# A vision transformer layer with a mixture of experts: expert rows counted in halves of 64, four tiles that mix two experts, biases gathered by GpSimd

## The chip, the core and the metric

The kernel runs on one core of one Trainium2 chip. The metric is the device time of one execution in microseconds (us). Before the change the median of three runs is 222.78 us (222.33 to 223.65). The engines are TensorE (PE in the profile; its weight loads are PEld), VectorE (DVE), ScalarE (ACT), GpSimd (POOL) and SyncE (SP), which only issues transfers. Each has its own instruction stream and waits for the others by semaphores.

## What is computed

1152 tokens (32 images of 36 patches) of 256 numbers go through patch embedding, attention with a sigmoid in place of the softmax, a layer norm, a mixture of experts and a second layer norm. The change is in the mixture:

```python
scores = jax.nn.softmax(xf @ gate_w.T, axis=-1)          # 1152 x 8
_, idx = lax.top_k(scores + gate_b, 2)                   # two experts per token
w = jnp.take_along_axis(scores, idx, axis=-1)
# for each token and each of its two experts e:
h = silu((x @ w1[e] + b1[e]) * (x @ w3[e] + b3[e]))      # 256 -> 352
y += w[e] * (h @ w2[e] + b2[e])                          # 352 -> 256
z = _expert(xf, sw1, sb1, sw3, sb3, sw2, sb2)            # one shared expert for all tokens
out = layernorm(x + y + z)
```

All is float32. How many of the 2304 pairs of token and expert fall to each expert is known only while the kernel runs.

## The kernel before

**Routing.** The pairs are sorted by expert into tiles of 128 rows, each expert's rows rounded up to whole tiles. Whatever the counts, (2304 - 8)//128 + 8 = 25 tiles are enough, and the kernel always works R = 25. VectorE ranks the experts of each token, TensorE counts by matmuls with ones (`prefix_done`), `find_slots` turns counts into a slot for each pair, `positions` builds masks, TensorE turns these into lists of tokens by slot (`slot_tokens`), `find_tokens` writes `idx`, `find_experts` the expert of each tile (`eid`), `find_rows` the row where each result goes (`dest`). Between these the units of the shared expert run: `shared_up` and `shared_down` on TensorE, `shared_up1` and `shared_silu` on ScalarE, `shared_gate` and `keep_shared` on VectorE.

**Tiles of the experts.** For tile r GpSimd gathers 128 rows of tokens into `xg` (an indirect DMA), TensorE transposes them, ScalarE copies them to `xT` and rounds them to `x_hi`, VectorE keeps the rest `x_lo`. `up(r)` multiplies by w3 in float32 (two matmuls, which the profile shows as four records) and by w1 as three products of rounded halves (six records, with `w1_hi` and `w1_lo`, which the profile calls `w_hi`, `w_lo`). `gate(r)` on VectorE adds the two biases (L932), multiplies (L942), and ScalarE applies silu. TensorE transposes the result, `down(r)` multiplies by w2 with b2 as one more row, VectorE copies to `yb` (`keep_y`), and GpSimd scatters the rows to `y_rows` in memory. The weights of all eight experts stay on chip and are addressed by the number in `eid`, which each engine loads to a register.

**Order.** Everything is written out by hand. A step of TensorE is `up(r)`, transposes of tile r+1, transposes of the hidden rows of r-1, `down(r-2)`. Tiles 0 to 3 and the last stand by themselves, the 20 between are a loop on the chip whose body has two steps (L1426 for TensorE; VectorE and ScalarE have loops of two steps as well). GpSimd runs its queue in order and without a loop: gather of r, then scatter of r-5 (`LAG` = 5), where the gather waits for the transposes of r-2 and the scatter for `yb`. The biases b1 and b3 of all experts are copied to all 128 partitions by two transfers of SyncE (L430, `scratch`), before the routing. After the loop SyncE fetches the results in token order, and TensorE, VectorE and ScalarE sum and norm them.

## Time and profile before

| | |
|---|---|
| median of 3 runs | 222.78 us |
| profiled execution | 223.68 us, its span 221.9 us |
| PE busy | 207.5 us (93%), 1834 records |
| PEld busy | 166.3 us (75%) |
| DVE busy | 126.2 us (57%) |
| ACT busy | 106.4 us (48%) |
| POOL busy | 92.2 us (42%) |
| clock granted to TensorE, mean | 0.989 of full |
| chain that ended last | PE 68%, issue 9%, POOL 9%, DVE 7%, DMA 3% |

The routing lies at about 68 to 93 us, the tiles of the experts at 98 to 201 us, the last sums behind that. A busy share is an average over these stages; a row of a timeline gives the start of an instruction (or of several alike), its length, the engine, the line in the kernel and the shapes, and in brackets how long the engine was idle before it and what ended that. Matmul records overlap, so the distance of two starts is the measure of one, not its length.

### The profile page before, as it was taken

To read this page: it belongs to the slowest core of one execution; us is meant where nothing else is said; L and a number is where in the kernel's file an instruction comes from. 1 tells how busy PE (TensorE), PEld (TensorE's weight loads), DVE (VectorE), ACT (ScalarE), POOL (GpSimd) and SP (SyncE) were. 2 spreads that over 40 slices of the span, in tenths; PEclk is the share of its full clock that TensorE was granted. 3 is DMA by queue.
4 is the path that set the end of the run, shared out by engine and by line. 5 is a ranking of instruction groups with operands and counts; after the bars stand their busy time and mean duration, and the time that the engine had idled before them with its cause. 6 is when DMAs were issued, how large, how long until landed. Compare 5 with 4: busy or idle time off the path is not lost.

```text
span 221.9 us, 5675 instructions
## 1 busy us (share of the span) xinstructions
PE 207.5 (93%) x1834; PEld 166.3 (75%) x1835; DVE 126.2 (57%) x366; ACT 106.4 (48%) x241; POOL 92.2 (42%) x132
## 2 busy tenths in 40 slices
PE   8889989998999999999999999999999999999770
PEld 7889866776766557776888888888888888887550
DVE  2789445454448879745464654645646556341672
ACT  5857697665562533144673443444435444321041
POOL 7700297666671000322355444554554533331061
PEclk9999999999999999999999999999999999999995
DMA  6999736565448860100122222122122221012934
GB/s 185 357 372 369 245 85 183 140 173 154 133 135 278 277 242 0 47 27 24 47 74 72 71 58 81 50 71 71 49 69 71 61 81 47 24 70 75 324 124 146
DMA packets 20103, 28.63 MB, mean 129 GB/s; under 512 B 2002, under 2 KB 16563, under 8 KB 20083
## 3 DMA queue, kind: packets, MB, share of 16 engines
q1 hardware_dynamic: 17684, 21.82, 30.4%
q0 software_dynamic: 2400, 6.56, 9.6%
q8 instruction: 12, 0.20, 0.4%
q14 instruction: 7, 0.06, 0.1%
HBM read 22.74 MB, written 5.64 MB: 128 GB/s over the span
## 4 chain that ended last, share of the span: by engine, by line
PE 68%; issue 9%; POOL 9%; DVE 7%; DMA 3%; ACT 1%; SPq 0%; DVEq 0%; POOLq 0%
PE ps_hi L1271 15%; PE ps_lo L1239 13%; PE ps_lo L1297 6%; PE ps_lo L1249 4%; PE ps_hi L1316 4%; PE ps_lo L1243 4%; PE ps_lo L1245 4%; PE ps_hi L1258 4%; POOL w_lo L517 3%; PE ps_hi L1189 3%; PE ps_lo L1164 2%; PE ps_hi L1227 2%; DMA yg<-y_rows 2%; PE ps_hi L1174 2%; PE ps_hi L1215 2%
## 5 line engine op out<-in xcount | busy, mean ns | idle before, releaser
L537 POOL DMA_INDIRECT xg<-h_rows,idx x25 | 24.4, 975 | 57.8 <-PE ps_hi L1227 36.7
L932 DVE TENSOR_TENSOR work<-ps_lo,scratch 128x352 f32<-128x352 f32 x50 | 23.9, 520 | 42.2 <-PE ps_lo L1249 42.2
L1271 PE MATMUL ps_hi<-w2s,hidT 128*128 x150 | 36.4, 380 | 0.0
L545 POOL DMA_INDIRECT y_rows<-yb,dest x25 | 24.7, 986 | 25.6 <-DVE yb L949 25.6
L1239 PE MATMUL ps_lo<-w3s,xT 128*128 x100 | 33.8, 459 | 0.4 <-ACT xT L703 0.4
L1271 PEld LDWEIGHTS ps_hi<-w2s,hidT 128*128 128x128 f32 x150 | 26.8, 191 | 2.7
L703 ACT ACTIVATE xT<-ps_hi 128x256 f32<-128x256 f32 x25 | 9.6, 382 | 36.1 <-PE ps_hi L1227 36.1
L1297 PE MATMUL ps_lo<-h1T,sw 128*128 128x384 f32 (+1 forms) x72 | 25.5, 493 | 0.3 <-DVE work L960 0.3
L598 ACT ACTIVATE scratch<-ps_lo 36x576 f32<-36x576 f32 x32 | 20.6, 645 | 10.5 <-PE ps_lo L1164 10.0
L1239 PEld LDWEIGHTS ps_lo<-w3s,xT 128*128 128x128 f32 x100 | 18.7, 189 | 7.2 <-issue 0.6
L1243 PE MATMUL ps_lo<-w_lo,x_hi 128*128 x50 | 22.8, 457 | 0.0
L711 ACT ACTIVATE work<-work 128x352 f32<-128x352 f32 x25 | 12.4, 496 | 16.1 <-DVE work L942 16.1
L1297 PEld LDWEIGHTS ps_lo<-h1T,sw 128*128 128x128 f32 (+1 forms) x72 | 12.4, 181 | 8.4 <-issue 3.0
L1245 PE MATMUL ps_lo<-w_hi,x_hi 128*128 x50 | 16.0, 321 | 0.0
L517 POOL TENSOR_TENSOR w_lo<-w1s,w_hi 128x352 fp32r<-128x352 f32 x16 | 14.5, 939 | 0.1
L827 DVE TENSOR_TENSOR scratch<-ps_hi,small_t 128x128 f32<-128x128 f32 x32 | 7.7, 282 | 10.2 <-PE ps_hi L1174 10.2
L667 ACT ACTIVATE work<-ps_lo,small_t 128x384 f32<-128x384 f32 (+1 forms) x9 | 5.2, 578 | 17.2 <-PE ps_lo L1297 17.2
L942 DVE TENSOR_TENSOR work<-work 128x352 f32<-128x352 f32 x25 | 13.0, 519 | 0.2
L949 DVE COPY yb<-ps_hi 128x256 f32<-128x256 f32 x25 | 10.5, 422 | 3.4 <-PE ps_hi L1271 3.4
L1258 PE MATMUL ps_hi<-ident,work 128*128 128x128 f32 (+1 forms) x75 | 12.3, 273 | 0.0
L1189 PE MATMUL ps_hi<-scratch 128*32 128x72 f32 x512 | 11.4, 229 | 0.8 <-ACT scratch L598 0.6
L1249 PE MATMUL ps_lo<-w_hi,x_lo 128*128 x50 | 12.2, 325 | 0.0
(187 smaller groups left out, 413.6 us busy)
## 6 DMA issues: line engine op xcount, KB each, us to landing
w1s<-in_w SPq DMA_DIRECT2D x8, 352.0 KB, 9.1
w3s<-in_w SPq DMA_DIRECT2D x8, 352.0 KB
scratch<-in_b SPq DMA_DIRECT2D x2, 1408.0 KB, 9.0
yg<-y_rows SPq DMA_DIRECT2D x9, 256.0 KB, 5.3
w2s<-in_w SPq DMA_DIRECT2D x8, 256.0 KB
wp<-in_wp_T SPq DMA_DIRECT2D x2, 864.0 KB, 8.1
wp<-in_wp_T SPq DMA_DIRECT2D x6, 272.0 KB, 4.6
h_rows<-resid SPq DMA_DIRECT2D x9, 128.0 KB, 2.1
```

The costliest lines, as they stand in the source:

```text
L517: nc.gpsimd.tensor_tensor(w1_lo[:, at], w1s[:, at], w1_hi[:, at], ALU.subtract).then_inc(w1_lo_ready, 1)
L537: nc.gpsimd.indirect_dma_start(out=xg[:, r % 2, :], out_offset=None, in_=h1_dram, in_offset=bass.IndirectOffsetOnAxis(ap=idx[:, r:r + 1], ...
L545: nc.gpsimd.indirect_dma_start(out=y_dram, out_offset=bass.IndirectOffsetOnAxis(ap=dest[:, r:r + 1], axis=0), in_=yb[:, r % 2, :], in_offs ...
L598: nc.scalar.activation(att[u][keys, :, queries].rearrange("k (p x) q -> k p x q", p=PAIRS), ps_lo[keys, PAIRS * u:PAIRS * (u + 1), 0:C * H ...
L932: v.tensor_tensor(dst, ps_lo[:, u * 2 + i, 0:HID], b13[:, bass.ds(e * H2 + i * HID, HID)], ALU.add).then_inc(done, 1)
L1239: mm(ps_lo[:, u * 2 + 1, 0:HID], xT[:, u, c * P:(c + 1) * P], w3s[:, c, bass.ds(e * HID, HID)], start=(c == 0), stop=(c == C - 1))
L1243: mm(ps_lo[:, u * 2, 0:HID], x_hi[:, u, c * P:(c + 1) * P], w1_lo[:, bass.ds(e * C * HID + c * HID, HID)], start=(c == 0), stop=False)
L1245: mm(ps_lo[:, u * 2, 0:HID], x_hi[:, u, c * P:(c + 1) * P], w1_hi[:, bass.ds(e * C * HID + c * HID, HID)], start=False, stop=False)
L1249: last = mm(ps_lo[:, u * 2, 0:HID], x_lo[:, u, c * P:(c + 1) * P], w1_hi[:, bass.ds(e * C * HID + c * HID, HID)], start=False, stop=(c == ...
L1258: last = nc.tensor.transpose(ps_hi[0:m, 1, j * P:(j + 1) * P], hid[:, u, s:s + m], ident[:, :])
L1271: last = mm(routed_y_bank(r), hidT[0:m, u, j, :], w2s[0:m, j, bass.ds(e * D, D)], start=(j == 0), stop=(j == NHC - 1))
L1297: last = mm(ps_lo[0:rows, 2 * u + j, 0:GT], sw13[:, c, at:at + rows], h1T[:, c, g * GT:(g + 1) * GT], start=(c == 0), stop=(c == C - 1))
```

## The change

Each expert's rows are now rounded up to 64. The whole tiles of an expert are "pure"; a last piece of 64 rows, where an expert has one, is a half, and two halves of two experts share one "mixed" tile. R is ((2304 - 8)//64 + 8 + 1)//2 = 22: 18 pure tiles and four mixed ones, which stand at the fixed positions 5, 9, 13 and 17. `find_slots` and `find_experts` count both kinds; `eid` has the expert of the upper and of the lower 64 partitions.

TensorE's loop has a body of four steps. The second one has `up` on halves: the 64 columns of each expert are one matmul each with that expert's w3 and w1, w1 as it is in float32. The fourth one has `down` on halves for the same tile. The weights of the second expert of a mixed tile, and w1 of both, are brought by five transfers of SyncE to `mix_w1`, `mix_w3` and `mix_w2`: the first set once `eid` is there, the others once the last mixed tile has used the buffers. The rows of biases are no longer spread ahead of time; GpSimd gathers one row of b1 and b3 (704 numbers) for each of the 128 partitions of each tile to `bg`, by a third indirect DMA per tile.

```diff
-    R = (TOP * TOK - E) // P + E
+    HALF = P // 2
+    R = -(-((TOP * TOK - E) // HALF + E) // 2)
+    MIXES = E // 2
+    PURE = R - MIXES
+    LOOP0, BODY, MIX_AT = 4, 4, 1
+    LOOP1 = LOOP0 + BODY * MIXES
+    MIX_POS = [LOOP0 + BODY * i + MIX_AT for i in range(MIXES)]
...
         @block.sync
-            sp.wait_ge(av_done, NA)
-            for i, b in enumerate((b1, b3)):
-                sp.dma_start(b13[:, 0:E * H2].rearrange("p (e x) -> p e x", e=E)[:, :, i * HID:(i + 1) * HID],
-                             b.partition_broadcast(P)).then_inc(rbias_loaded, 16)
-
+            sp.wait_ge(eid_ready, 1)
+            sp.wait_ge(w1_lo_ready, C * E)
+            sp.wait_ge(weights_loaded, 16 * (3 * E + 1))
+            for i, n in enumerate(MIX_POS):
+                own = sp.value_load(eid[0:1, n:n + 1], min_val=0, max_val=E - 1)
+                e = sp.value_load(eid[HALF:HALF + 1, n:n + 1], min_val=0, max_val=E - 1)
+                if i:
+                    sp.wait_ge(mm1_done, MIX_POS[i - 1] + 1)
+                for at, w, x in ((mix_w1[:, 0], w1, own), (mix_w1[:, 1], w1, e), (mix_w3[:, :, :], w3, e)):
+                    sp.dma_start(at, w[bass.ds(x, 1)].rearrange("o (c p) n -> p (o c) n", p=P)).then_inc(mix_up_loaded, 16)
+                if i:
+                    sp.wait_ge(mm2_done, SF + MIX_POS[i - 1] + 1)
+                sp.dma_start(mix_w2[:, 0:NHC - 1, :], w2s[:, 0:NHC - 1, bass.ds(e * D, D)]).then_inc(mix_down_loaded, 16)
...
         @block.gpsimd
+            def gather_biases(r):
+                if r >= 2:
+                    pool.wait_ge(bg_loaded[r % 2], 16 * (r // 2))
+                    pool.wait_ge(up3_ready, r - 1)
+                nc.gpsimd.indirect_dma_start(
+                    out=bg[:, r % 2, :], out_offset=None, in_=b13,
+                    in_offset=bass.IndirectOffsetOnAxis(ap=eid[:, r:r + 1], axis=0),
+                ).then_inc(bg_loaded[r % 2], 16)
...
             for r in range(R + LAG):
-                if r < R:
+                if r == 0:
+                    gather(0)
+                    gather(1)
+                    pool.wait_ge(eid_ready, 1)
+                elif 2 <= r < R:
                     gather(r)
                 if r == LAG:
                     pool.wait_ge(dest_ready, 1)
                 if r >= LAG:
                     scatter(r - LAG)
+                if r < R:
+                    gather_biases(r)
...
         @block.vector
             def gate(r, u):
-                e = dve.value_load(eid[0:1, bass.ds(r, 1)], min_val=0, max_val=E - 1)
+                dve.wait_ge(bg_loaded[u], 16 * (r // 2 + 1) if isinstance(r, int) else (r - u + 2) * 8)
                 dve.wait_ge(mm1_done, r + 1)
...
-                    v.tensor_tensor(dst, ps_lo[:, u * 2 + i, 0:HID], b13[:, bass.ds(e * H2 + i * HID, HID)],
+                    v.tensor_tensor(dst, ps_lo[:, u * 2 + i, 0:HID], bg[:, u, i * HID:(i + 1) * HID],
                                     ALU.add).then_inc(done, 1)
...
         @block.tensor
-            def up(r, u):
+            def up(r, u, mixed=None):
...
+                if mixed is not None:
+                    pe.wait_ge(mix_up_loaded, mixed * 12)
+
+                def halves(bank, c, own, other):
+                    for at, w in ((0, own), (HALF, other)):
+                        last = mm(ps_lo[at:at + HALF, bank, 0:HID], xT[:, u, c * P + at:c * P + at + HALF], w,
+                                  start=(c == 0), stop=(c == C - 1))
+                    return last
+
+                if mixed is not None:
+                    for c in range(C):
+                        halves(u * 2 + 1, c, w3s[:, c, bass.ds(e * HID, HID)], mix_w3[:, c, :])
+                    for c in range(C):
+                        last = halves(u * 2, c, mix_w1[:, 0, c, :], mix_w1[:, 1, c, :])
+                    last.then_inc(mm1_done, 1)
+                    return
...
-            def down(r, u):
+            def down(r, u, mixed=None):
...
+                if mixed is not None:
+                    pe.wait_ge(mix_down_loaded, mixed * 8)
...
+                        mm(routed_y_bank(r)[0:HALF, :], hidT[0:m, u, j, 0:HALF], own, start=start, stop=stop)
+                        last = mm(routed_y_bank(r)[HALF:P, :], hidT[0:m, u, j, HALF:P], mix_w2[0:m, j, :],
+                                  start=start, stop=stop)
...
-            with pe.Fori(LOOP0, LOOP1 - 1, 2) as r:
-                step(r, 0)
-                step(r + 1, 1)
+            with pe.Fori(LOOP0, LOOP1 - BODY + 1, BODY) as r:
+                for k in range(BODY):
+                    step(r + k, k % 2, r if k == MIX_AT else None, r if k == MIX_AT + 2 else None)
```

The constants `tile_at` (the first slot of each tile) are now seven small instructions of VectorE instead of one, at 12 us. Three places in the order of instructions follow.

TensorE in the body of the loop, `up` of a tile, before (ISA and REGISTER_ALU rows work out addresses and waits):

```order
L1239 MATMUL ps_lo<-w3s,xT 128x352
L1239 ISA
L1239 MATMUL ps_lo<-w3s,xT 128x352
L1243 ISA
L1243 MATMUL ps_lo<-w_lo,x_hi 128x352
L1245 REGISTER_ALU
L1245 MATMUL ps_lo<-w_hi,x_hi 128x352
L1243 ISA
L1243 MATMUL ps_lo<-w_lo,x_hi 128x352
L1245 REGISTER_ALU
L1245 MATMUL ps_lo<-w_hi,x_hi 128x352
L1249 MATMUL ps_lo<-w_hi,x_lo 128x352 x2
```

and now, for the tile at the second place of the body (`mix_w` is the buffer of the second expert):

```order
L1303 REGISTER_ALU
L1307 ISA
L1307 MATMUL ps_lo<-w3s,xT 64x352
L1307 MATMUL ps_lo<-mix_w,xT 64x352
L1307 ISA
L1307 MATMUL ps_lo<-w3s,xT 64x352
L1307 MATMUL ps_lo<-mix_w,xT 64x352 x5
L1287 REGISTER_ALU
```

Of the eight products of a tile, two in float32 with w3 and six rounded ones with w1, the first w3 product is cut off above; now there are eight float32 products of 64 rows each, and the `x_hi` and `x_lo` of such a tile are not read.

VectorE at the head of `find_slots`, which all of the routing waits for, before:

```order
L976 TENSOR_SCALAR count_i<-ps_hi 128x8
L977 TENSOR_SCALAR room<-count_i 128x8
L978 TENSOR_TENSOR cmp_c<-room,tri_i 128x64
L980 TENSOR_REDUCE sstart<-cmp_c 128x8
L981 TENSOR_TENSOR place<-ps_hi,sstart 128x72
L983 TENSOR_TENSOR tmp<-hot,place 128x144
```

and now (`tables` is the scratch that `cmp_c` and the masks lie in):

```order
L1031 TENSOR_SCALAR room<-count_i 128x8
L1032 TENSOR_SCALAR room<-count_i 128x8
L1033 TENSOR_TENSOR tables<-room,tri_i 128x128
L1035 TENSOR_REDUCE sstart<-tables 128x16
L1037 TENSOR_TENSOR tend<-sstart,room 128x16
L1038 TENSOR_SCALAR mixed_at<-tend 128x1
L1039 SCALAR_TENSOR_TENSOR jump<-sstart,mixed_at,tend 128x8
L1041 TENSOR_TENSOR tables<-ps_hi,room 128x72
L1043 TENSOR_TENSOR place<-ps_hi,sstart 128x72
L1045 TENSOR_TENSOR tables<-tables,jump 128x72
L1047 TENSOR_TENSOR place<-place,tables 128x72
L1048 TENSOR_TENSOR tmp<-hot,place 128x144
```

Between the sums of rooms (`sstart`) and `place` there are four instructions and behind it two more; one more makes the second `room`.

GpSimd's indirect DMAs from the first tile on, before (`xg` gathers, `y_rows` scatters):

```order
L537 DMA xg<-h_rows,idx 128x256 x6
L545 DMA y_rows<-yb,dest 5504x256
L537 DMA xg<-h_rows,idx 128x256
L545 DMA y_rows<-yb,dest 5504x256
L537 DMA xg<-h_rows,idx 128x256
```

and now:

```order
L566 DMA xg<-h_rows,idx 128x256 x2
L576 DMA bg<-in_b,eid 128x704 x2
L566 DMA xg<-h_rows,idx 128x256
L576 DMA bg<-in_b,eid 128x704
L566 DMA xg<-h_rows,idx 128x256
L576 DMA bg<-in_b,eid 128x704
L566 DMA xg<-h_rows,idx 128x256
L576 DMA bg<-in_b,eid 128x704
L566 DMA xg<-h_rows,idx 128x256
L584 DMA y_rows<-yb,dest 5120x256
L576 DMA bg<-in_b,eid 128x704
L566 DMA xg<-h_rows,idx 128x256
```

The gathers of biases (`bg`) stand behind each gather of tokens, and each is ahead of the next tile's gather of tokens; only gathers 0 and 1 come before any of them.

## Rows read from the trace of the kernel before

**Rows 1.** Busy times by window: length, PE, PEld, DVE, ACT, POOL, clock, DMA, GB/s
```profile
140.00:150.00 10.00, 10.00 (x53) 8.36 (x52) 5.04 (x12) 3.95 (x11) 5.08 (x6) 1.00 0.21 66
```

**Rows 2.** Timeline of TensorE, one step: start, length, engine, line, operation
```profile
107.98 1.35 PE L1239 MATMUL ps_lo<-w3s,xT 128*128 x4
108.89 0.59 PE L1243 MATMUL ps_lo<-w_lo,x_hi 128*128 x1
109.32 0.32 PE L1245 MATMUL ps_lo<-w_hi,x_hi 128*128 x1
...
110.13 0.38 PE L1227 MATMUL ps_hi<-ident,xg 128*128 128x128 f32 x2
110.35 0.49 PE L1258 MATMUL ps_hi<-ident,work 128*128 128x128 f32 x3
110.67 1.46 PE L1271 MATMUL ps_hi<-w2s,hidT 128*128 x6
111.97 0.76 PE L1239 MATMUL ps_lo<-w3s,xT 128*128 x2
```

**Rows 3.** Timeline of TensorE in an attention tile
```profile
51.45 0.44 PE L1174 MATMUL ps_hi<-ident,hT_all 128*128 128x128 f32 x2
51.82 0.71 PE L1189 MATMUL ps_hi<-scratch 128*32 128x72 f32 x32
```

**Rows 4.** Timeline of the routing, and of VectorE behind the constants
```profile
80.47 0.22 DVE L980 TENSOR_REDUCE sstart<-cmp_c 128x8 f32<-128x64 f32 x1
80.72 0.23 DVE L981 TENSOR_TENSOR place<-ps_hi,sstart 128x72 f32<-128x72 f32 x1
...
83.70 0.61 DVE L960 SCALAR_TENSOR_TENSOR work<-ps_lo,small_t,work 128x384 f32<-128x384 f32 x1
...
84.23 3.01 DVE L1008 TENSOR_SCALAR scratch<-iota_b,lo_f 128x128 bf16<-128x128 bf16 x18
...
84.66 2.34 PEld L1297 LDWEIGHTS ps_lo<-h1T,sw 128*128 128x128 f32 x8
...
90.86 0.18 DVE L1003 CAST eid<-eid_c 128x25 int32<-128x25 f32 x1
...
15.48 2.03 DVE L772 TENSOR_TENSOR first_lo<-wp,first_hi 128x864 fp32r<-128x864 f32 x2 [0.74 <-ACT first_hi L638]
```

**Rows 5.** Timeline of GpSimd, VectorE, SyncE; landing of gathers
```profile
110.44 0.96 DVE L932 TENSOR_TENSOR work<-ps_lo,scratch 128x352 f32<-128x352 f32 x2 [1.83 <-PE ps_lo L1249]
...
111.28 0.97 POOL L537 DMA_INDIRECT xg<-h_rows,idx  x1 [0.87 <-PE ps_hi L1227]
...
196.53 0.97 POOL L545 DMA_INDIRECT y_rows<-yb,dest  x1 [2.81 <-DVE yb L949]
197.83 0.97 POOL L545 DMA_INDIRECT y_rows<-yb,dest  x1 [0.33 <-DVE yb L949]
...
62.51 0.37 SPq L402 DMA_DIRECT2D w3s<-in_w  x1
65.49 0.37 SPq L405 DMA_DIRECT2D w2s<-in_w  x1
...
DMA to landing us min/median/max: 2.7/3.0/3.6
```

**Rows 6.** Timeline of the first tiles: gate of tile 0, transposes of tile 3
```profile
100.80 0.96 DVE L932 TENSOR_TENSOR work<-ps_lo,scratch 128x352 f32<-128x352 f32 x2 [0.99 <-PE ps_lo L1249]
...
106.13 0.38 PE L1227 MATMUL ps_hi<-ident,xg 128*128 128x128 f32 x2
```

**Rows 7.** Page: instruction counts, code queue; DMA queues 96 to 116, 112 to 196
```profile
PE 207.5 (93%) x1834; PEld 166.3 (75%) x1835; DVE 126.2 (57%) x366; ACT 106.4 (48%) x241; POOL 92.2 (42%) x132
...
q8 instruction: 12, 0.20, 0.4%
...
q8 instruction: 2, 0.03, 0.8%
...
q14 instruction: 1, 0.01, 0.0%
```

More of the change, by code:

```diff
@@ L16, with vit_layer @@
 MASKED = -1e30
-def vit_layer(nc, wp_T, small, w1, b1, w3, b3, w2, b2, sw1, sw3, sw2, sb2, out):
+def vit_layer(nc, wp_T, small, w1, w3, b13, w2, b2, sw1, sw3, sw2, sb2, out):
     K_IN = wp_T.shape[0]
@@ L50, in vit_layer @@
     DT = 3
-    R = (TOP * TOK - E) // P + E
+    HALF = P // 2
[5 more added lines that the diff above has]
+    MIX_POS = [LOOP0 + BODY * i + MIX_AT for i in range(MIXES)]
+    PURE_POS = [n for n in range(R) if n not in MIX_POS]
+    SLOT = [PURE + MIX_POS.index(n) if n in MIX_POS else PURE_POS.index(n) for n in range(R)]
     MIXED = (0, 1, 4)
@@ L205, in vit_layer @@
         count_i = sb("count_i", [P, E], I32)
-        room = sb("room", [P, E], I32)
-        cmp_c = sb("cmp_c", [P, E, E])
-        sstart = sb("sstart", [P, E])
-        tend = sb("tend", [P, E])
+        room = sb("room", [P, 2, E], I32)
+        cmp_c = route_f(2 * E * E).rearrange("p (i e j) -> p i e j", i=2, e=E)
+        sstart = sb("sstart", [P, 2, E])
+        tend = sb("tend", [P, 2, E])
+        mixed_at = sb("mixed_at", [P, 1])
+        jump = sb("jump", [P, E])
+        over = route_f(NT * E).rearrange("p (t e) -> p t e", e=E)
         slot_f = sb("slot_f", [P, TOP, NT])
@@ L256, in vit_layer @@
         ones_ready = sem("ones_ready")
-        rbias_loaded = sem("rbias_loaded")
+        bg_loaded = [sem(f"bg_loaded{i}") for i in range(2)]
+        mix_up_loaded = sem("mix_up_loaded")
+        mix_down_loaded = sem("mix_down_loaded")
         pool_chain = sem("pool_chain")
@@ new lines, in find_slots @@
+                link(v.scalar_tensor_tensor(out=jump[:, :], in0=sstart[:, 1, :], scalar=mixed_at[:, :],
+                                            in1=tend[:, 0, :], op0=ALU.add, op1=ALU.subtract))
+                v.tensor_tensor(over[:, :, :], before_own, room[:, 0, :].unsqueeze(1).broadcast_to([P, NT, E]),
+                                ALU.is_ge)
+                link(v.tensor_tensor(place[:, :, :], before_own,
+                                     sstart[:, 0, :].unsqueeze(1).broadcast_to([P, NT, E]), ALU.add))
@@ L983, in find_slots @@
+                link(v.tensor_tensor(over[:, :, :], over[:, :, :],
+                                     jump[:, :].unsqueeze(1).broadcast_to([P, NT, E]), ALU.mult))
+                link(v.tensor_tensor(place[:, :, :], place[:, :, :], over[:, :, :], ALU.add))
                 link(v.tensor_tensor(tmp[:, :, :, :], hot[:, :, :, :],
```

87 lines of the change are left out of this document (54 added, 33 removed).

## The prediction, as it was made before the change was timed

> **What bounds the kernel now.** I read the busy times by window first. From 140 to 150 us TensorE (PE) is busy for all 10.00 us, VectorE for half of that and GpSimd (POOL) for 5.08 us [rows 1]; the other windows between 110 and 200 us look the same, so while tiles of tokens go through the experts nothing but TensorE's own work sets the pace. The reader should then look at one step in the timeline of TensorE [rows 2]: the matmuls with w3 begin at 107.98 us and those of the next tile at 111.97 us, so a step is 3.99 us, and it has no idle mark. Its parts, from start to start: 0.91 us to the first product with w1 and 1.24 us on to the transpose (2.15 together), 0.22 us and 0.32 us for the two groups of transposes, 1.30 us for the down projection. A step that is left out is therefore worth its whole 3.99 us, and an instruction that is put on TensorE there costs all of itself. What stands behind the loop (the last gathers of results, the norm) is left as it is.
>
> **Steps saved.** R falls from 25 to 22: 3 x 3.99 = 12.0 us less.
>
> **The four mixed tiles, on TensorE.** Both halves of a mixed tile need their own weights, and w1 is used as plain float32 there in place of three rounded products. The four records of w3 take 1.18 us (0.295 each: four of them show 1.35 us and two 0.76, and (1.35 - 0.76)/2 = 0.295 [rows 2]); the six short w1 products take 2.15 - 1.18 = 0.97 us, 0.16 each. A mixed tile has four float32 matmuls for w3 and four for w1, each on half of the rows, and each is two records: 16 in all. If the two halves run beside each other they take 8 x 0.295 = 2.36 us, 0.21 more than now; one after the other 4.72 us, 2.57 more. The down projection is 6 records of 0.216 us now (1.30), 12 on halves: nothing more if side by side, 1.30 more if not. The nearest row is the attention product: 32 records of 72 columns on 32 columns of the array take 0.71 us in all [rows 3]. By the w3 records (0.295/352 per column) one takes 0.060 us, so 32 in a row would be 1.93 us: four run at once. Those products stand in the program as the halves do, one part of the array after the other. I take side by side. Changing the shape costs a little: two transposes start 0.11 us apart (0.22/2 [rows 2]), and the first attention product starts 0.20 us behind the second transpose (51.45 + 0.17 to 51.82, where 0.44 - 0.27 is the distance of the two [rows 3]), so 0.09 us is lost per change of shape. A mixed tile has four changes (into and out of up and down): 0.37 us. Together 0.58 us a tile, **2.3 us for four**; up to 17.0 us for four (4 x (3.87 + 0.37)) if the halves do not overlap.
>
> **Routing.** find_slots gets seven instructions more on VectorE. Five wait for the one before them, as those at 80.47 and 80.72 us do, 0.25 us apart [rows 4]; two (the second room, the comparison) wait for nothing and take about half: 5 x 0.25 + 2 x 0.12 = 1.5 us, and 0.1 us for tables twice as wide; three shorter masks (22 columns for 25) give back 0.2. What follows is 1.4 us later. First comes shared_gate(4), done at 83.70 + 0.61 = 84.31 us; TensorE loads the weights of the unit that waits for it at 84.66 us [rows 4]. There is 0.25 us of room, then TensorE waits: 1.15 us. The position masks (from 84.23, 3.01 us) come 1.4 us later as well, which the same delay of slot_tokens covers, but the expert numbers (last instruction 90.86 us [rows 4]) and the additions behind them are on VectorE 1.4 to 1.8 us later, and TensorE waits for those additions. I take **1.4 us**, bounds 0.8 and 2.0. The seven constants worked out at 12 us instead of one add 0.65 us to VectorE, which then idles 0.74 us for ScalarE anyway [rows 4]: nothing.
>
> **GpSimd's queue.** Each tile now has a third indirect DMA, 128 rows of 2,816 bytes, in a queue that runs in order. Issued back to back one such DMA takes 1.30 us (196.53 to 197.83, of which 0.97 are busy [rows 5]). No row has longer rows of data. Its price lies between 0.97 us (same 128 rows) and 2.67 us (by bytes, 0.97 x 2.75); on the SyncE queue a load of 352 KB and one of 256 KB both take 0.37 us to issue [rows 5], and I take 1.0 us. Then GpSimd needs 3 x 1.3 = 3.9 us of a step of 3.99: just enough. The new wait for the gate of tile r-2 stands ahead of the gather of tile r+1. In steady state, with up(r-2) starting at 0: its additions end at 110.44 + 0.96 - 107.98 = 3.4 us [rows 2, 5], GpSimd answers a release 0.77 us later (transposes end at 110.51, gather at 111.28 [rows 2, 5]), the bias DMA starts at 4.2, the gather at 5.5 and lands 3.0 us on [rows 5], 8.5; TensorE transposes that tile at 8.0 + 2.15 = 10.1. There are 1.6 us of room. At the beginning there are fewer: the gate of tile 0 ends at 101.76 + 1.4 = 103.2 us, bias(2) starts at 103.9, gather(3) at 105.2, landed at 108.2, where TensorE wants it at 106.13 + 1.4 = 107.5 [rows 6]: **0.7 us** once, bounds 0 and 1.5. The scatters keep their lag of five tiles, and VectorE loses a register load, which is off the path.
>
> The Trainium skill, "DMA: Bandwidth & Descriptors", section "Anatomy of one DMA — SWDGE (gpsimd) path", calls the cost of making descriptors small and says many can be emitted before it shows, and gives 2.0 us plus bytes/436e3 for a whole DMA; as an estimate from that page the 360 KB of biases would land 2.8 us after issue. The trace has 3.0 us for the 131 KB of tokens, so I would expect some 3.5 us.
>
> **SyncE's loads.** For each mixed tile five transfers bring 1.4 MB, four times, while gathers land. They are asked for a whole loop body (16 us) ahead. They can only slow gathers beside them, which have 1.6 us to spare. **0.5 us** in all, bounds 0 and 3. The bias broadcast that goes (2.8 MB before the routing) had nothing waiting.
>
> **Sum.** -12.0 + 2.3 + 1.4 + 0.7 + 0.5 = -7.1 us. The profiled execution took 223.68 us, so 216.6; the median of the runs is 0.9 us below it, so 215.7 us. The forecast's own range is 213.2 to 218.0 (all low bounds: -9.6; halves whose records overlap only in pairs, one record late at each end: 4 x 0.51 = 2.0 more).
>
> **Rival A, code of the loop.** TensorE's loop body is written for four tiles instead of two. Twelve pieces of code of 16 KB were brought to TensorE; two of them between 96 and 116 us, and none while the loop ran from 112 to 196 us, where the one piece is of another queue [rows 7]. So a body of two tiles stays where it is. The page counts 1,834 matmul and 1,835 weight records; 18 tiles of 42 records each were repeats of the loop, so the program has some 2,900 of them, which with registers and waits is about 250 instructions to a piece. The new body has 96 matmul and 96 weight records (3 pure ups of 10, one of 16, 20 transposes, 3 pure downs of 6, one of 12) and, by the share of the others, 60 to 85 registers and waits: more than a piece. If the piece with the beginning is gone at the jump back, it is fetched again, three times in four rounds. The nearest price is a DMA's 2.7 us from issue to landing at the least [rows 5], less the matmuls already queued, about 1.3 us (the down projection): 1.4 us x 3 = 4.2 us, so 219.9 us. For it: the body must cross a border. Against it: nothing in this trace jumps back over one.
>
> The Trainium skill, "Runtime: NRT & Kernel Launch", section "Instruction fetch mechanics", speaks for this rival: a taken branch whose target is not in the current window of two pages has to wait for a fetch, and pages are 16 KiB of 256 instructions. It also gives TensorE a larger instruction memory than the other engines, which speaks against it. Its sum would be the 219.9 us above if the first sentence holds and 215.7 if the second does.
>
> **Rival B, GpSimd becomes the bound (slower).** If the bias DMA costs 2.67 us of GpSimd's time, a step of GpSimd is 1.3 + 1.3 + 3.0 = 5.6 us against 3.99. Over 20 tiles that is 32 us, less the 1.6 us of room: 215.7 + 30 = 246 us. It turns the gain into a loss once a step is longer by (7.1 + 1.6)/20 = 0.44 us than TensorE's, that is at a bias DMA of 1.5 us busy. For it: 2.75 times the bytes; against it: the issue times on SyncE and the number of rows, which is the same.
>
> **Rival C, the halves do not overlap (slower).** 17.0 in place of 2.3 us: 230.4 us. Against it stands the attention product; for it, that the halves read long rows (352 columns) and take half of their weights through registers.
>
> **How the numbers follow.** Forecast 0.55, rival A 0.22, rival B 0.12 (0.04 of it in mild forms that stay faster), rival C 0.05, other (a buffer's wait under the new loads) 0.06. Faster by over 0.5% (1.1 us, about what can be told from no change) is the forecast, A, the mild B and most of the rest: 0.81; slower 0.14, same 0.05. The range 213.2 to 221.6 leaves out B and C and the worst of A. I put the time at 215.9, the forecast with a touch for the pairs.
>
> **What would show it.** In the profile after: 22 gathers, 22 bias DMAs and 22 scatters on GpSimd, each about 0.97 us; steps without a mixed part at 3.99 us; a mixed up part of about 2.5 us, a mixed down part of 1.4 us; TensorE idle near 85 us for VectorE's gate by about 1.1 us; a wait of the fourth transpose for its gather. Idle time of TensorE every fourth step with code pieces beside it would be A; gathers that land late in every step, with GpSimd never idle, B; up parts near 5 us, C. The prediction is wrong if TensorE idles in the steps for anything else.

## The result and the profile after

The changed kernel takes 225.49 us (median of 4 runs, 224.69 to 226.43); the kernel before, on the same chip, 222.75. The ratio is 1.012 (95% interval 1.0065 to 1.0173): slower by 1.2%, where 215.9 us was forecast. The profiled execution took 224.69 us, its span is 222.9 us. Here and below a median is over all runs of a kernel, while ratios leave out a kernel's runs that took over 1.5% more than its fastest, so the two can differ a little.

The page after: busy times, the two DMA queues of data, and the chain that ended last by engine.

```profile
PE 201.5 (90%) x1819; PEld 151.1 (68%) x1820; DVE 122.4 (55%) x363; ACT 101.7 (46%) x226; POOL 109.7 (49%) x148
...
q1 hardware_dynamic: 20348, 24.71, 34.3%
q0 software_dynamic: 3872, 13.70, 19.8%
...
PE 36%; DMA 8%; issue 3%; DVE 2%; POOL 2%; ACT 0%; SPq 0%; DVEq 0%; POOLq 0%
```

The same two queues on the page before:

```profile
q1 hardware_dynamic: 17684, 21.82, 30.4%
q0 software_dynamic: 2400, 6.56, 9.6%
```

TensorE is busy for 6.0 us less. But the software queue, which carries the token gathers, now moves twice the bytes, and DMA has 8% of the last chain where it had 3%. Busy times by window say the same (length, PE, PEld, DVE, ACT, POOL, clock, DMA, GB/s); the second line answers to [rows 1]:

```profile
130.00:140.00 10.00, 9.27 (x59) 6.06 (x57) 4.48 (x10) 3.46 (x10) 6.71 (x7) 1.00 0.60 166
140.00:150.00 10.00, 9.60 (x53) 7.28 (x51) 5.43 (x12) 4.13 (x12) 7.07 (x8) 1.00 0.82 270
```

PE was busy for all 10.00 us of such a window before, at 66 GB/s. Now it is 9.60 us at 270 GB/s. TensorE's timeline after, cut to the places that tell (in brackets the idle time before a row and what ended it):

```profile
99.74 1.37 PE L1319 MATMUL ps_lo<-w3s,xT 128*128 x4
...
104.52 0.44 PE L1291 MATMUL ps_hi<-ident,xg 128*128 128x128 f32 x2 [0.31 <-DMA xg<-h_rows,idx]
...
109.46 0.44 PE L1291 MATMUL ps_hi<-ident,xg 128*128 128x128 f32 x2 [1.54 <-DMA xg<-h_rows,idx]
...
110.48 1.56 PE L1355 MATMUL ps_hi<-w2s,hidT 128*128 x6 [0.25 <-issue]
111.88 1.35 PE L1319 MATMUL ps_lo<-w3s,xT 128*128 x4
...
119.94 0.51 PE L1307 MATMUL ps_lo<-w3s,xT 128*64 x1
119.95 0.51 PE L1307 MATMUL ps_lo<-mix_w,xT 128*64 128x352 f32 x1
...
122.46 0.44 PE L1291 MATMUL ps_hi<-ident,xg 128*128 128x128 f32 x2
...
131.70 0.42 PE L1357 MATMUL ps_hi<-w2s,hidT 128*64 x1 [0.30 <-issue]
...
133.65 1.45 PE L1319 MATMUL ps_lo<-w3s,xT 128*128 x4 [0.43 <-issue]
...
191.30 1.35 PE L1319 MATMUL ps_lo<-w3s,xT 128*128 x4
```

The first `up` starts at 99.74 us, the last at 191.30 (before: 98.32 and 191.84). A step with nothing in its way is still 3.98 us (111.88 to the next `up` at 115.86). The two halves of a mixed tile start 0.01 us apart (119.94, 119.95), so they run side by side. Marked idle are waits for a gather, and "issue" ahead of a down projection and of the first `up` behind the jump. The ends of both programs: the DRAINs of GpSimd and SyncE (duration in ns, start), after:

```profile
L77 POOLq DRAIN  x1: 6075/6075/6075, 216.6 to 216.6; - x1
...
L77 SPq DRAIN  x1: 13/13/13, 221.0 to 221.0; - x1
```

and before:

```profile
L69 POOLq DRAIN  x1: 4767/4767/4767, 216.8 to 216.8; - x1
...
L69 SPq DRAIN  x1: 7/7/7, 221.7 to 221.7; - x1
```

SyncE knew the whole output stored at 221.0 us, 0.7 us sooner than before. But the program ends when GpSimd's DRAIN does, at 216.6 + 6.1 = 222.7. So the span divides as follows (differences taken before rounding):

| stretch, us | before | after | difference |
|---|---|---|---|
| start to first up | 98.3 | 99.7 | +1.4 |
| first up to last up | 93.5 (24 steps) | 91.6 (21 steps) | -2.0 |
| last up to output stored | 29.9 | 29.7 | -0.2 |
| output stored to end | 0.2 | 1.9 | +1.7 |

The question is where the second line lost 10 us of its 12.

### The profile page after: what moved, and what is told of

Read it like the earlier page. It is cut to its first block, busy times and chain, and to the rows that moved or that the text cites. A ratio compares the mean times of both kernels' runs of the same rounds, so it can differ in the third digit from the quotient of the medians.

```text
span 222.9 us, 5441 instructions
## 1 busy us (share of the span) xinstructions
PE 201.5 (90%) x1819; PEld 151.1 (68%) x1820; DVE 122.4 (55%) x363; ACT 101.7 (46%) x226; POOL 109.7 (49%) x148
## 4 chain that ended last, share of the span: by engine, by line
PE 36%; DMA 8%; issue 3%; DVE 2%; POOL 2%; ACT 0%; SPq 0%; DVEq 0%; POOLq 0%
PE ps_hi L1355 9%; PE ps_lo L1319 7%; PE ps_lo L1307 5%; DMA xg<-h_rows,idx 4%; PE ps_hi L1338 3%; PE ps_hi L1357 3%; PE ps_hi L1291 2%; DMA yg<-y_rows 2%; PE ps_lo L1329 2%; PE ps_lo L1325 2%; PE ps_lo L1323 2%; DMA y_rows<-yb,dest 1%; POOL bg L576 1%; POOL rstd L611 1%; DVE stats L1154 1%
## 5 line engine op out<-in xcount | busy, mean ns | idle before, releaser
L986 DVE TENSOR_TENSOR work<-ps_lo,bg 128x352 f32<-128x352 f32 x44 | 21.0, 519 | 40.4 <-PE ps_lo L1329 29.5
L566 POOL DMA_INDIRECT xg<-h_rows,idx x22 | 21.3, 970 | 29.9 <-DVE idx L1083 22.2
L576 POOL DMA_INDIRECT bg<-in_b,eid x22 | 23.4, 1065 | 21.9 <-DVE work L986 17.5
L1355 PE MATMUL ps_hi<-w2s,hidT 128*128 (+1 forms) x108 | 26.5, 383 | 0.5 <-issue 0.5
L1319 PE MATMUL ps_lo<-w3s,xT 128*128 x72 | 24.8, 466 | 1.4 <-issue 1.2
L1355 PEld LDWEIGHTS ps_hi<-w2s,hidT 128*128 128x128 f32 (+1 forms) x108 | 19.3, 190 | 3.1 <-issue 0.9
L1319 PEld LDWEIGHTS ps_lo<-w3s,xT 128*128 128x128 f32 x72 | 13.0, 189 | 8.0 <-issue 3.6
L1323 PE MATMUL ps_lo<-w_lo,x_hi 128*128 x36 | 16.4, 456 | 0.0
L977 DVE TENSOR_TENSOR x_lo<-xT,x_hi 128x256 fp32r<-128x256 f32 x22 | 9.4, 428 | 5.7 <-ACT x_hi L750 4.5
L1325 PE MATMUL ps_lo<-w_hi,x_hi 128*128 x36 | 11.5, 321 | 0.0
```

The costliest lines, as they stand in the source:

```text
L566: nc.gpsimd.indirect_dma_start(out=xg[:, r % 2, :], out_offset=None, in_=h1_dram, in_offset=bass.IndirectOffsetOnAxis(ap=idx[:, SLOT[r]:SL ...
L576: nc.gpsimd.indirect_dma_start(out=bg[:, r % 2, :], out_offset=None, in_=b13, in_offset=bass.IndirectOffsetOnAxis(ap=eid[:, r:r + 1], axis=0),
L986: v.tensor_tensor(dst, ps_lo[:, u * 2 + i, 0:HID], bg[:, u, i * HID:(i + 1) * HID], ALU.add).then_inc(done, 1)
L1319: mm(ps_lo[:, u * 2 + 1, 0:HID], xT[:, u, c * P:(c + 1) * P], w3s[:, c, bass.ds(e * HID, HID)], start=(c == 0), stop=(c == C - 1))
L1323: mm(ps_lo[:, u * 2, 0:HID], x_hi[:, u, c * P:(c + 1) * P], w1_lo[:, bass.ds(e * C * HID + c * HID, HID)], start=(c == 0), stop=False)
L1325: mm(ps_lo[:, u * 2, 0:HID], x_hi[:, u, c * P:(c + 1) * P], w1_hi[:, bass.ds(e * C * HID + c * HID, HID)], start=False, stop=False)
```

## The experiments

All times are medians; "stage" is first up to last up in the profiled execution. Each ratio is to runs of the kernel before on the same chip at the same time (medians of 222.7 to 223.1 us).

**What delays TensorE: bias gathers or reloads?** `no_bias_gathers` (first diff), `no_mix_reloads` (second), both together, and the kernel before with three tiles less.

```diff
-                if r < R:
+                if r < 2:
                     gather_biases(r)
-                dve.wait_ge(bg_loaded[u], 16 * (r // 2 + 1) if isinstance(r, int) else (r - u + 2) * 8)
+                dve.wait_ge(bg_loaded[u], 16)
```
```diff
-            for i, n in enumerate(MIX_POS):
+            for i, n in enumerate(MIX_POS[:1]):
-                    pe.wait_ge(mix_up_loaded, mixed * 12)
+                    pe.wait_ge(mix_up_loaded, 48)
-                    pe.wait_ge(mix_down_loaded, mixed * 8)
+                    pe.wait_ge(mix_down_loaded, 32)
```
```diff
-    R = (TOP * TOK - E) // P + E
+    R = (TOP * TOK - E) // P + E - 3
-        LOOP1 = R - 1
+        LOOP1 = R - 2
```

> The changed kernel with only the first two of its 22 bias gathers; the later tiles read the rows of tiles 0 and 1, so their biases are wrong. Everything else, the reloads of the mixed weights by SyncE too, is as in the changed kernel (profiled 224.7 us, median 225.5). Theory 1 (the bias DMAs hold up the token gathers, by waiting for the gate in GpSimd's queue and by 360 KB ahead of 131 KB in the DMA queue; a late gather also takes away the lead of TensorE's front end, so that register work before the mixed down and the jump shows): the 1.5 us wait for gather 3, the idle marks in the loop (some 5 us) and 1.9 us of GpSimd's DRAIN at the end go: 215.5 to 217 us, gathers land in 3.0 to 3.5 us. Theory 2 (SyncE's reloads hold up the gathers): only the start and the DRAIN gain, 220 to 222 us, gathers land in 4 us or more. Theory 3 (the register work and the jump of the body of four steps cost by themselves): gathers land early, but 0.3 us before each mixed down and 0.4 us at each jump stay, 218 to 220 us.

> The changed kernel with only the first set of mixed weights loaded by SyncE; mixed tiles 2 to 4 use the weights of the first, so their values are wrong. All 22 bias gathers stay. Theory 1: at most 1 us is gained, 224 to 225 us, gathers land in about 4 us and the idle marks stay. Theory 2: gathers land in 3.0 to 3.5 us, the idle marks of the loop go, 219 to 220 us; the DRAIN stays at 6 us.

> Both of the two above left out (biases and the weights of mixed tiles 2 to 4 wrong). Theories 1 and 2: 214.5 to 216 us, no idle of TensorE in the loop but for the shape changes. Theory 3: as without the bias gathers, 218 to 220 us.

> The kernel before with 22 tiles in place of 25 (whole tiles of 128 only; rows that would lie in tiles 22 to 24 are dropped). It prices the three steps saved: 3 x 3.99 = 12.0 us less than before, 211.7 us profiled, 210.8 median. If the end is set by anything but TensorE (scatters, GpSimd), less is gained, 213 us or more.

Measured: without bias gathers 217.41 us (ratio 0.974, 0.970 to 0.977), stage 86.5; without reloads 220.76 (0.990, 0.986 to 0.993), stage 88.2; without both 217.33 (0.975), stage 85.3; before with 22 tiles 210.39 (0.944), stage 81.6. The steps saved are worth 93.5 - 81.6 = 11.9 us. Theory 1 gave 215.5 to 217 and theory 2 220 to 222 for the first run; it is theory 1, nearly. But theory 1 also gave at least 224 without reloads, and that failed: reloads count too. Leaving out both gains no more than leaving out the bias gathers. The two losses are not two terms of a sum: in the loop each needs the other. The stretch from the `up` of tile 3 to the last shows it best, 75.34 us in `neither`, 75.35 with reloads alone, 75.93 with bias gathers alone and 79.42 in the changed kernel. The 1.3 us by which the stage without bias gathers is longer than that of `neither` lie wholly ahead of it, between the `up` parts of tiles 0 and 2 (7.09 against 5.82 us), where both kernels do the same. `no_halves`, further below, also does the same there and took 6.97 us: that step varies, so a difference of 1 us between two stages means little until one knows in which step it lies. Theory 3 fails, as this timeline of `neither` shows (starts of three `up` parts; the jump back lies between the first two):

```profile
125.96 1.35 PE L1319 MATMUL ps_lo<-w3s,xT 128*128 x4
130.19 1.45 PE L1319 MATMUL ps_lo<-w3s,xT 128*128 x4
...
134.38 0.51 PE L1307 MATMUL ps_lo<-w3s,xT 128*64 x1
```

The step over the jump takes 4.23 us and has no idle mark; it also holds the mixed down projection.

**Wait or bytes?** Two runs take apart what a bias gather does to the next token gather: `four_bias_buffers` removes its wait for the gate and keeps the bytes, `small_bias_rows` keeps the wait and removes the bytes (8 KB a tile in place of 360 KB).

```diff
-                if r >= 2:
-                    pool.wait_ge(bg_loaded[r % 2], 16 * (r // 2))
-                    pool.wait_ge(up3_ready, r - 1)
+                if r >= 4:
+                    pool.wait_ge(bg_loaded[r % 4], 16 * (r // 4))
+                    pool.wait_ge(up3_ready, r - 3)
```
```diff
-                    out=bg[:, r % 2, :], out_offset=None, in_=b13,
+                    out=bg[:, r % 2, :] if r < 2 else bg[:, r % 2, 0:16], out_offset=None, in_=b13 if r < 2 else bs,
```

> The changed kernel with four buffers for the gathered biases in place of two: the bias gather of tile r waits for the gate of r-4 and not of r-2, so it never stands still ahead of the next token gather. The order of GpSimd's queue, the number of DMAs and all bytes stay. If the wait for the gate is what makes token gathers late (theory 1a), they are issued some 2 us earlier and the idle marks of the loop go as they did without bias gathers: the changed kernel's 225.5 us less some 5, 220 to 221 (GpSimd's DRAIN at the end, 66 DMAs, stays at 6.1 us). If the 360 KB ahead of each token gather in the DMA queue are (theory 1b), they are issued earlier but the idle stays: 224 to 225.5 us.

> The changed kernel, but from tile 2 on each bias gather brings only 16 numbers per row (8 KB a tile in place of 360 KB; the rest of the biases stay those of tiles 0 and 1, so they are wrong). Same 66 indirect DMAs, same queue, same waits for the gate. With the four bias buffers (221.1 us, 4.4 less than the changed kernel) the wait alone was taken away. If the wait for the gate is what costs (theory 1a), little is gained here: 223.5 to 225.5 us. If the bytes in the DMA queue make the gathers late (theory 1b), the idle marks go here too: 220.5 to 222 us. That both are needed, as the runs without reloads suggest, means that taking away either one is enough: 221 us.

Measured: 221.13 us (0.993, 0.989 to 0.997), stage 89.3, and 220.25 us (its four runs from 218.57 to 222.35; 0.986, 0.981 to 0.992), stage 86.8. The medians fall by 4.4 and 5.2 us, but the traces part the two. The profiled runs took 223.24 and 222.35 us, 2.1 above the medians; the clock was 1.00 through both stages and fell to 0.69 and 0.66 only from 205 to 210 us, in the last sums.

At the start the wait matters most. With small rows the step before tile 3's `up` takes 5.43 us, where the changed kernel has 6.36 and the kernel before 4.09: the wait for the gate is worth 1.34 us there, the bytes 0.9 more. With four buffers the start is healed (4.10). In the loop it is the bytes. With small rows only 0.1 us of its 4.1 is still lost. With four buffers 3.8 us still is (3.0 in `four_buffers_early_drain` below), at two places, behind the reloads issued at 120.4 and at 156.3 us (2.2 and 1.7 us), and nothing behind those at 139.4. Gathers are issued 6.0 to 9.5 us ahead of their use there, but some land later than in the changed kernel:

```profile
DMA to landing us min/median/max: 3.1/4.5/6.5
```

So an early issue alone is not enough in the loop, and the 4.4 us of the median are more than the 2.3 us by which the stage of this trace is shorter; that rest stays open.

Two of the four lost steps of that loop have another reason beside late gathers. They are longer by 0.9 and 1.1 us, and both stand behind a register load of TensorE that itself took long, 1.66 and 2.03 us where nearly all take 0.30:

```profile
L1297 PEldq TENSOR_LOAD <-eid x1: 1662/1662/1662, 134.3 to 134.3; - x1
```
```profile
136.63 0.51 PE L1308 MATMUL ps_lo<-w3s,xT 128*64 x1 [0.81 <-DVE work L997]
```

The load ends at 135.96 us and the first matmul comes 0.67 us later; the product of VectorE named in the brackets is that of the tile just before, and this `up` waits only for the one of the tile before that. From 104 us on the slowest of the loads ahead of an `up` took 0.32 us without reloads, 0.54 without bias gathers and in `neither`, 0.87 with small rows and 2.03 with four buffers. Loads far longer than 0.54 us thus come only with both kinds of traffic; the changed kernel has them up to 1.59 us and loses 0.4 of its 4.1 us behind one (0.81 us, at 173.1). What makes them long was not tried.

Landing times of the token gathers issued from 108 to 185 us (us from issue) tell the same. First `neither`, then `no_mix_reloads` (bias gathers alone), `no_bias_gathers` (reloads alone), and the changed kernel with both:

```profile
DMA to landing us min/median/max: 2.7/2.8/3.9
```
```profile
DMA to landing us min/median/max: 3.0/3.4/4.7
```
```profile
DMA to landing us min/median/max: 2.7/3.6/5.7
```
```profile
DMA to landing us min/median/max: 2.9/4.6/5.1
```

The kernel before had 2.7/3.0/3.6 [rows 5]. GpSimd's timeline after shows how little time is given:

```profile
142.26 1.13 POOL L576 DMA_INDIRECT bg<-in_b,eid  x1 [0.83 <-DVE work L986]
143.69 0.95 POOL L566 DMA_INDIRECT xg<-h_rows,idx  x1 [0.30 <-issue]
144.95 0.99 POOL L584 DMA_INDIRECT y_rows<-yb,dest  x1 [0.30 <-issue]
```

The gather issued at 143.69 is used by the transposes at 148.83 us, 5.1 us later. A landing of 3.0 us fits, one of 4.6 to 5.1 us is at the edge. Without bias gathers a gather is issued as soon as its buffer is free, 6.8 to 7.7 us ahead of its use, and then even the 5.7 us of the slowest fit.

**Bias gathers in the kernel before.** 25 unread bias gathers at the same places, first into one buffer, then into four.

```diff
+            def gather_biases(r):
+                pool.wait_ge(eid_ready, 1)
+                pool.wait_ge(bx_loaded, 16 * r)
+                nc.gpsimd.indirect_dma_start(
+                    out=rest_of_hT[:, 0:H2], out_offset=None, in_=bx,
+                    in_offset=bass.IndirectOffsetOnAxis(ap=eid[:, r:r + 1], axis=0),
+                ).then_inc(bx_loaded, 16)
```

> The kernel before, with the 25 bias gathers added to GpSimd's queue at the places of the changed kernel; nothing reads what they bring and they wait for no gate, only for the one before to land. It has 75 indirect DMAs, and by a line through the four DRAINs measured so far (4.28 us at 44 indirect DMAs, 4.44 at 46, 4.77 at 50, 6.07 at 66: 0.082 us each) its DRAIN takes 6.8 us, which ends the program 2.0 us later: 225.2 us median where before has 223.1. The gathers land in 3.4 to 4.5 us instead of 3.0, which the steps hide; if TensorE idles in the steps, 226 us or more. If the DRAIN doesn't depend on the count: 223.1.

> The kernel before with 25 unread bias gathers again, now into four buffers, so that each waits only for the one four tiles before. The run with one buffer took 247 us as each waited some 4.1 us for the one before to land; this was my own wait and not the bytes. Now only the DRAIN of 75 indirect DMAs (6.8 us) should be left: 2.0 us over before, 224.9 us, gathers landing in 3.0 to 3.6 us and no idle of TensorE in the loop. If 360 KB per tile delay the gathers beyond the room of the steps by themselves, 227 us or more.

Measured: 247.28 us (1.112) with one buffer, 224.80 (1.010, 1.008 to 1.011) with four. The first expectation missed what my buffer did: each gather waits for the landing of the one before, 34.8 us in all, and GpSimd's round becomes 4.8 us. With four the steps are all 3.99 us again. So neither the third DMA per tile nor its bytes cost TensorE anything where gathers are issued early and no reloads run; only GpSimd's DRAIN is 2.0 us longer (6.81 against 4.77), as is the median. The run with one buffer is worth reading all the same, since there the old TensorE code meets late gathers:

```profile
142.40 0.44 PE L1243 MATMUL ps_hi<-ident,xg 128*128 128x128 f32 x2 [0.54 <-DMA xg<-h_rows,idx]
...
143.48 1.56 PE L1287 MATMUL ps_hi<-w2s,hidT 128*128 x6 [0.31 <-issue]
145.20 1.45 PE L1255 MATMUL ps_lo<-w3s,xT 128*128 x4 [0.16 <-issue]
...
149.28 1.35 PE L1255 MATMUL ps_lo<-w3s,xT 128*128 x4
...
151.53 0.44 PE L1243 MATMUL ps_hi<-ident,xg 128*128 128x128 f32 x2
...
152.60 1.56 PE L1287 MATMUL ps_hi<-w2s,hidT 128*128 x6 [0.30 <-issue]
154.32 1.45 PE L1255 MATMUL ps_lo<-w3s,xT 128*128 x4 [0.16 <-issue]
```

The transposes at 151.53 us are 0.1 us late (2.25 behind their `up`, 2.15 in [rows 2]), which isn't even marked, and the step from 149.28 to 154.32 us is 1.05 us longer than 3.99.

**What the issue marks are.** TensorE's register load for the down projection in the changed kernel, its start in two windows (126 to 136, then 184 to 190 us; two loads each):

```profile
L1342 PEldq TENSOR_LOAD <-eid x2: 302/504/705, 130.8 to 134.8; - x2
```
```profile
L1342 PEldq TENSOR_LOAD <-eid x2: 303/304/306, 184.0 to 189.0; - x2
```

The mixed down projection at 131.70 us has 0.30 us of idle; its load (0.302 us) started 0.9 us before. The one at 185.75 has none; its load started 1.75 us before. That distance is the lead of the register work. `register_load_first` moves this load ahead of the transposes that wait for the gather.

```diff
             def step(r, u, mix_up=None, mix_down=None):
                 up(r, u, mix_up)
+                e = None
+                if not isinstance(r, int) or r >= 2:
+                    e = pe.value_load(eid[0:1, bass.ds(r - 2, 1)], min_val=0, max_val=E - 1)
...
-                    down(r - 2, u, mix_down)
+                    down(r - 2, u, mix_down, e)
```

> The changed kernel, whole, with one instruction group of TensorE moved: the expert's number for the down projection is loaded to its register ahead of the transposes of the next tile (where a late gather stops TensorE), not behind them. In the changed kernel's trace the load starts 0.9 us before the mixed down projection where the gather was late (130.8 and 131.70, 0.30 us of idle marked issue) and 1.7 us before it where it was not (184.0 and 185.75, no idle). If the lost lead of the register work is what the issue marks are, those ahead of the down projections (1.3 us in all: 0.8 at the mixed ones, 0.5 at the others) go and those at the jump back (1.2 us) stay or shrink: 224.0 us median, 90.3 us from the first up to the last where the changed kernel has 91.56. If they are code that is fetched again, or waits of the matmuls that the profile doesn't name, they stay: 225.5 us.

Measured: 223.35 us (1.003, 1.0006 to 1.0055), 2.1 less than the changed kernel, but the stage only 0.5 us shorter (91.1); of the 1.3 us by which the span is shorter, the rest lies outside of it. Waits of TensorE from 96 to 192 us in the changed kernel (us in total, times, longest):

```profile
PE ps_hi L1291 <- DMA xg<-h_rows,idx: 1.9, 2, 1.5
PE ps_lo L1319 <- issue: 1.2, 3, 0.4
PE ps_hi L1357 <- issue: 0.8, 3, 0.3
PE ps_hi L1355 <- issue: 0.5, 2, 0.2
```

and with the load moved:

```profile
PE ps_hi L1291 <- DMA xg<-h_rows,idx: 5.0, 5, 1.6
```

Every issue mark is gone, those at the jump too, so they were register work that had lost its lead, not code being fetched. But most of the time came back as open waits for gathers, of which the slowest landed after 6.7 us. The marks tell where the loss shows, not its cause.

**The end of the program.**

```diff
+            nc.gpsimd.drain()
             for i, (a, b) in enumerate(BATCHES):
                 pool.wait_ge(mv2_ready, b)
```

> The changed kernel with one more DRAIN of GpSimd right behind its last scatter, where it idles for 9.7 us before the last norms. If a DRAIN pays for the indirect DMAs since the one before it, the last one takes under 1 us and SyncE's wait for the output ends the program 1.8 us sooner: 223.7 us median. If it pays for all DMAs of the program, or for something else, nothing changes: 225.5.

> The changed kernel with four bias buffers and the early DRAIN together. If the two losses are separate, they add: 225.5 - 4.4 - 1.9 = 219.2 us, with a whole result.

Measured: 223.58 us for the changed kernel (its runs spread from 220.8 to 227.0), 220.69 (0.989, 0.985 to 0.993) with four buffers. The last DRAIN in the first run:

```profile
L77 POOLq DRAIN  x1: 661/661/661, 215.9 to 215.9; - x1
```

In both the program ends 0.2 us behind SyncE's DRAIN, so the 1.7 us are regained. The sum of 219.2 us for both was not reached: the median gained 0.4 us where 1.7 were due. That profiled run has a stage of 89.5 us, near the 89.3 of four buffers alone, but otherwise divided: 7.04 us between the `up` parts of tiles 0 and 2, and 0.8 us less lost in the loop. The spread (219.3 to 221.1 here, 219.9 to 223.2 without the DRAIN) doesn't let me say more.

**The halves.** `neither` with whole tiles in the mixed places.

```diff
-                    step(r + k, k % 2, r if k == MIX_AT else None, r if k == MIX_AT + 2 else None)
+                    step(r + k, k % 2)
```

> The kernel without bias gathers and reloads (217.3 us) with the four mixed tiles computed like whole ones, with the weights of the upper expert only: all of the change that is left is the routing and 22 tiles. It prices the halves on TensorE. My sum had 0.58 us for each, 2.3 in all: 215.0 us. The traces without bias gathers show 16.84 us for a body of four steps against 4 x 3.99 = 15.96, 0.88 for each: 213.8 us.

Measured: 215.16 us (0.964, 0.961 to 0.968; runs from 213.85 to 218.11, too wide to tell 213.8 from 215.0). The trace does tell: all steps of the loop are 3.99 us, where `neither` has 4.42, 3.99, 4.23 and 4.19. A mixed tile costs 0.43 + 0.24 + 0.20 = 0.87 us. The profiled run was the longest of the four; its clock fell only behind the stage, as shown at the end.

**A version that beats both.** `bias_table` goes back to a table of biases spread by SyncE, and adds them in two halves for mixed tiles; `bias_table_gate_order` then puts the product of a mixed gate ahead of `x_lo`. Both compute the whole result.

```diff
+                parts = [(0, P, own)]
+                if mixed:
+                    other = dve.value_load(eid[HALF:HALF + 1, bass.ds(r, 1)], min_val=0, max_val=E - 1)
+                    parts = [(0, HALF, own), (HALF, P, other)]
...
-                    v.tensor_tensor(dst, ps_lo[:, u * 2 + i, 0:HID], bg[:, u, i * HID:(i + 1) * HID],
-                                    ALU.add).then_inc(done, 1)
+                    for a, b, e in parts:
+                        ins = v.tensor_tensor(dst[a:b], ps_lo[a:b, u * 2 + i, 0:HID],
+                                              b13t[a:b, bass.ds(e * H2 + i * HID, HID)], ALU.add)
+                    ins.then_inc(done, 1)
```

> The changed kernel without any bias gather and with the whole result: b1 and b3 of all experts are spread to all partitions by one transfer of SyncE as in the kernel before, and VectorE adds them, for a mixed tile in two halves of 64 partitions with the two experts' numbers (its loop has a body of four steps then). 44 indirect DMAs. Theory 1 expects the time without bias gathers, 217.4 us, or less, as the two bias gathers at the start are gone too: 215.5 to 217. If the longer gate of mixed tiles (two adds more, 1 us) shows in TensorE's steps: up to 4 us more.

> The kernel with the bias table (217.0 us, whole result) with VectorE's product of a mixed gate ahead of the rest of x for the next tile. In its trace the step behind a mixed tile takes 4.20 us, not 3.99, four times: the mixed gate's four additions end 1 us later, and the transposes of its hidden rows wait. With 0.43 us of other work moved behind the product, these four steps should take 3.99 us: 85.1 us from the first up to the last in place of 85.92, 216.2 us median. If x_lo is then late for the next up, nothing is gained.

Measured: 217.00 us (0.975, 0.971 to 0.978), stage 85.9, and 216.44 us (0.970, 0.967 to 0.973), stage 85.1. The reloads are all still there; in the second kernel's timeline a body of four steps goes from 118.08 to 134.92 us with no idle:

```profile
118.08 0.51 PE L1302 MATMUL ps_lo<-w3s,xT 128*64 x1
...
122.50 1.35 PE L1314 MATMUL ps_lo<-w3s,xT 128*128 x4
126.49 1.35 PE L1314 MATMUL ps_lo<-w3s,xT 128*128 x4
130.72 1.45 PE L1314 MATMUL ps_lo<-w3s,xT 128*128 x4
134.92 0.51 PE L1302 MATMUL ps_lo<-w3s,xT 128*64 x1
```

## Why the prediction was wrong, step by step

- **Steps saved, -12.0.** Right: 93.5 - 81.6 = 11.9 us.
- **Mixed tiles, +2.3.** The mechanism was right (halves side by side; the mixed up 119.94 to 122.46, 2.5 us as said), the size too low: 0.87 us a tile against 0.58, 3.5 us in all. The term that was mis-sized is the change of shape. With 0.21 for the up itself, 0.66 is left for four changes, 0.16 each and not 0.09; that all of the rest is the changes is worked out, not tried. The attention row behind "four run at once" gives 1.93/0.71 = 2.7 at once as it stands; the two halves needed here do run side by side.
- **Routing, +1.4.** Right within 0.2: up(0) starts 1.42 us later; from the first `room` (80.00 before, 80.19 after) it is 1.23, the rest lies ahead of the change. TensorE waited 0.73 us for VectorE's gate at 85.96 us, where 1.15 was forecast.
- **First gathers, +0.7.** Mis-sized, and outside its bounds (0 and 1.5): 2.2 us more than without bias gathers and reloads. gather(3) was issued at 105.16 us, as forecast (105.2), but landed at about 109.4, 4.2 us later and not 3.0, as the bias rows were ahead of it (with small rows this step is 0.9 us shorter); and the down projection behind the late transposes shows 0.25 us of register work that had lost its lead.
- **SyncE's loads, +0.5.** This is the step that failed most: together with the bias rows it is 4.1 us in the loop (91.6 - 85.3 - 2.2), above my bound of 3; bias rows alone cost 0.6 us there and reloads alone nothing. The room of 1.6 us was worked out with the landing of the kernel before, 3.0 us. The issue times came as computed (the gather at 143.69 us is 5.1 us ahead of use, where I had 4.6), but landings rose to 4.6 us in the median and 5.1 at most. A gather 0.1 to 0.3 us late then cost its step up to 1.1 us, as the register work behind it lost its lead, a term that the sum didn't have. I had charged the new bytes to GpSimd's issue time, where they cost little (1.05 us busy against 0.97; bounds were 0.97 to 2.67), and to the bias rows' own landing ("some 3.5 us", measured 3.4 to 7.4, median 4.6). I left the tokens behind them at the old 3.0.
- **The tail, 0.** Missed: 1.7 us. "What stands behind the loop is left as it is" is true of its code, but the DRAIN counts what was issued before it.
- **The range.** Its low end doesn't follow from the text: with the low bounds given there the sum is -12.0 + 2.3 + 0.8 = -8.9 us, not -9.6. With the high ones of routing, first gathers and loads it is -3.2 us, 219.6 us, which the forecast's own range (to 218.0) left out, and the measured time lies above that too.
- **Rival A** is refuted: the step over the jump is 3.99 us in `no_halves`. **Rival C** is refuted by the pairs of records. **Rival B** had the wrong mechanism (GpSimd was not short of time, a round is 4 us) but stood nearest in its sign: token gathers late, from the one queue.

In sum, against -7.1 forecast: -11.9 + 3.5 + 1.4 + 2.2 + 4.1 + 1.7 = +1.0 us, with under 0.3 either way at other places; the profiled spans differ by 1.0. The median after lies 0.8 us above its profiled run, where before it was 0.9 below. That last part stays open: no run here explains why this kernel's runs spread more.

The Trainium skill, "DMA: Bandwidth & Descriptors", section "Anatomy of one DMA — SWDGE (gpsimd) path", agrees with the trace in that making the descriptors of the bias DMA costs little (1.05 us). By an estimate from the page's formula the bias rows would land after 2.8 us, and the fastest took 3.4. Of "Runtime: NRT & Kernel Launch", section "Instruction fetch mechanics", the sentence on the branch speaks of a wait that no run here shows: with nothing else in the way (`no_halves`) the step over the jump took 3.99 us like the others.

## What to carry to other kernels

Before putting a transfer into a queue that feeds the critical engine, work out the room with the landing that the new traffic will give, not with the old one, and look at the wait that the new transfer stands on: here few bytes healed the loop, an early issue only the start, and both missing cost 6 us. A stall of 0.1 us can cost 1 us where an engine's register work needs its lead. Count the indirect DMAs of a GpSimd program; a DRAIN put where it idles takes them off the end.

## What the hardware showed that was not expected

- **GpSimd's last DRAIN grows with the number of indirect DMAs.** 4.28 us at 44, 4.44 at 46, 4.77 at 50, 6.07 at 66 and 6.81 at 75: 0.082 us for each. The bytes don't count (6.07 with small rows as well). A DRAIN in between resets it (0.66 us).
- **TensorE's register work needs some 0.9 us from its load to the first matmul**, and is hidden only while it runs further ahead (1.75 us at 184.0). The load itself takes 0.30 us, but up to 2.03 us in kernels that gather biases and reload weights at once. A wait that is barely visible takes what lead is left: 0.1 us late, 1.05 us lost in that step.
- **The clock can fall in the last sums.** In the profiled run of `no_halves` TensorE, busy for 3.59 us of one window of 5 us at its full clock, was granted 0.57 of it in the next (2.81 us busy) and 0.75 in the third (the lower of its two levels, 1.2 GHz, for a part of each); from last up to stored output took 33.3 us there and 29.7 in `neither`, where the mean clock was 0.996. Columns as above:

```profile
195.00:200.00 5.00, 3.59 (x17) 2.82 (x15) 1.18 (x3) 0.22 (x1) 0.00 (x0) 1.00 0.53 144
200.00:205.00 5.00, 2.81 (x7) 2.28 (x8) 2.52 (x8) 0.00 (x0) 0.00 (x0) 0.57 0.87 322
205.00:210.00 5.00, 5.00 (x19) 4.07 (x17) 3.65 (x12) 1.54 (x3) 2.52 (x6) 0.75 0.16 55
```

The profiled runs of `four_bias_buffers` and `small_bias_rows` show it too (0.69 and 0.66 from 205 to 210 us), that of `neither` doesn't (1.00), and it is why stages of the trace, not medians alone, decided between kernels 1 us apart. What sets it off was not tried.
